# A routed expert layer with a Fourier filter: mirror folds for the filter and the expert weights, border tiles first

### What is the reference?

```python
xn = _layernorm(x)
x1 = ifft(fft(xn) * filt).real                    # 512 -> 512, a symmetric circular filter
bits = (sigmoid(x1 @ W_el + b_el) > 0.5)          # 24 bits, then a small correction
s = x1 + corrected @ W_le + b_le
probs = softmax(xn @ router_w.T)                  # 8 experts
topk_vals, topk_idx = top_k(probs, 2)
topk_w = topk_vals / (topk_vals.sum(-1) + 1e-6)
combined = expert_weights[topk_idx] applied to xn # 512 x 512 each
g = silu(sum(topk_w * (combined + topk_vals)))
out = x + s * g
```

### What was edited?

The filter is symmetric, so a half of a row folded onto its mirror image splits it again: the two halves of 256 become four quarters of 128, and each of the four filter blocks is now a 128-wide product (before, the first two were 128 wide, the last two 256). The input fold therefore works on two sides of 256 with reversed reads, and the result is unfolded with reversed writes. The expert weights are folded in the same way: their rows are reordered in memory outside the kernel, and each expert has two more additions and all four parts the same scale. The residuals of four experts are made by TensorE (a scaled identity times the weights, minus the high part) and copied out by ScalarE. The tiles are put in another order, those which need an extra sum first; in the first 28 main tiles the extra sum is added as before, in the last 100 there is no load of it, and ScalarE scales the first expert product into `t2`.

```diff
+    ON_PE = 4
+    LOW_BANKS = (1, 3, 4, 2)
...
-            with eng.Fori(XR + 1, MR - 1) as i:
+            with eng.Fori(XR + 1, 2 * XR) as i:
                 for k in range(U):
                     step(i, k)
+            with eng.Fori(2 * XR, MR - 1) as i:
+                for k in range(U):
+                    step(i, k, single=True)
             for k in range(U):
-                step(MR - 1, k, last=True)
+                step(MR - 1, k, last=True, single=True)
...
+                    if not single:
+                        extra_sum(*at(i, k, 2))
...
-                G.tensor_tensor(diff[:, DIFF_AT[e]], w[:, 0:CH], w[:, CH:C], ALU.subtract).then_inc(wdiff_ready, 1)
+                d = diff[:, DIFF_AT[e]]
+                G.tensor_tensor(d, w[:, 0::2], w[:, 1::2], ALU.add).then_inc(wadd_ready, 1)
+                pool.wait_ge(norm_ready, e + 1)
+                G.tensor_tensor(w[:, 1::2], w[:, 0::2], w[:, 1::2], ALU.subtract).then_inc(wdiff_ready, 1)
+                pool.wait_ge(wadd_ready, 1)
+                G.tensor_tensor(quart[:, e, 0], d[:, 0], d[:, 1], ALU.add)
+                G.tensor_tensor(quart[:, e, 1], d[:, 0], d[:, 1], ALU.subtract).then_inc(wadd_ready, 1)
                 pool.wait_ge(wdiff_ready, 1)
-                pool.wait_ge(norm_ready, e + 1)
-                G.tensor_tensor(w[:, 0:CH], w[:, 0:CH], w[:, CH:C], ALU.add).then_inc(wadd_ready, 1)
-                pool.wait_ge(wadd_ready, 1)
-                G.tensor_tensor(quart[:, e, 0], w[:, 0], w[:, 1], ALU.add)
-                G.tensor_tensor(quart[:, e, 1], w[:, 0], w[:, 1], ALU.subtract).then_inc(pool_halves, 1)
+                pool.wait_ge(wadd_ready, 2)
+                G.tensor_tensor(d[:, 0], w[:, 1], w[:, 3], ALU.add)
+                G.tensor_tensor(d[:, 1], w[:, 1], w[:, 3], ALU.subtract).then_inc(pool_halves, 1)
...
+            pool.wait_ge(wpm_ready, NE - 1)
+            pool.wait_ge(wsc_ready, 1)
+            for n in range(ON_PE):
+                G.tensor_scalar(scaled[n], ident[:, :], wscale[:, EXPERT_ORDER[n], 1:2], None, ALU.mult).then_inc(scaled_ready, 1)
+            scatter(R - 2, R % 2)
...
+            def low(n):
+
+                e = EXPERT_ORDER[n]
+                for c in range(C):
+                    act.wait_ge(low_mm, C * n + c + 1)
+                    nc.scalar.activation(w_lo[:, e, c], psum[:, LOW_BANKS[c]], ACT.Copy).then_inc(low_out, 1)
+            for n in range(3):
+                high(EXPERT_ORDER[n])
+            low(0)
+            high(EXPERT_ORDER[3])
+            low(1)
+            for n in range(4, NE - 1):
+                high(EXPERT_ORDER[n])
...
+                if single:
+                    act.wait_ge(coef_picked, 2 * m + 1)
+                    act.wait_ge(z_ready, m - 1)
+                    act.wait_ge(e_done, 2 * m + 1)
+                    nc.scalar.activation(t2[:, b], psum[:, 4 + b], ACT.Copy, scale=cab[:, k, 0:1]).then_inc(t_ready, 1)
                 if not (last and k + 2 >= U):
                     high_part(*at(i, k, 2))
                 act.wait_ge(y_done, m + 1)
                 if not (first_main(i) and k < 2):
                     act.wait_ge(s_ready, m - 1)
-                nc.scalar.activation(ysb2[:, b, Q:E], psum[:, 2 + b, Q:E], ACT.Copy, scale=1.0 / (XS * CS)).then_inc(y_copied, 1)
+                nc.scalar.activation(ysb2[:, b, 0:H], psum[:, 2 + b, H:E], ACT.Copy, scale=1.0 / (XS * CS)).then_inc(y_copied, 1)
...
+            low(2)
+            low(3)
+            high(EXPERT_ORDER[NE - 1])
...
+            dve.wait_ge(c_copied, 2)
+            V.tensor_tensor(cqf[:, 0:2], cf[:, :, 0, 0:Q], cf[:, :, 0, H - 1:Q - 1:-1], ALU.add)
+            link(V.tensor_tensor(cqf[:, 2:C], cf[:, :, 0, 0:Q], cf[:, :, 0, H - 1:Q - 1:-1], ALU.subtract))
             link(V.tensor_scalar(cq_hi[:, :, :], cqf, 0.5, None, ALU.mult))
             V.scalar_tensor_tensor(cq_lo[:, :, :], cqf, 0.5, cq_hi[:, :, :], ALU.mult, ALU.subtract).then_inc(c_lo_ready, 1)
-            dve.wait_ge(c_copied, 2)
-            V.tensor_tensor(c_lo[:, :, :], psum[:, 7].rearrange("p (k h) -> p k h", k=CH), c_hi[:, :, :],
-                            ALU.subtract).then_inc(c_lo_ready, 1)
...
             def low_parts(n):
-                if n + 1 < NE:
-                    low_sums(n + 1)
+                low_sums(n)
...
-                link(V.tensor_tensor(diff[:, DIFF_AT[e]], w[:, 0:CH], w[:, CH:C], ALU.subtract))
+                d = diff[:, DIFF_AT[e]]
+                V.tensor_tensor(d, w[:, 0::2], w[:, 1::2], ALU.add)
                 dve.wait_ge(norm_ready, e + 1)
-                link(V.tensor_tensor(w[:, 0:CH], w[:, 0:CH], w[:, CH:C], ALU.add))
-                V.tensor_tensor(quart[:, e, 0], w[:, 0], w[:, 1], ALU.add)
-                V.tensor_tensor(quart[:, e, 1], w[:, 0], w[:, 1], ALU.subtract).then_inc(wpm_ready, 1)
+                link(V.tensor_tensor(w[:, 1::2], w[:, 0::2], w[:, 1::2], ALU.subtract))
+                V.tensor_tensor(quart[:, e, 0], d[:, 0], d[:, 1], ALU.add)
+                link(V.tensor_tensor(quart[:, e, 1], d[:, 0], d[:, 1], ALU.subtract))
+                V.tensor_tensor(d[:, 0], w[:, 1], w[:, 3], ALU.add)
+                V.tensor_tensor(d[:, 1], w[:, 1], w[:, 3], ALU.subtract).then_inc(wpm_ready, 1)
...
+            V.tensor_reduce(upto_n, up_to, AXX, ALU.add)
+            V.tensor_reduce(shared, to_tile[:, 0, 0:NX], AXX, ALU.max)
+            link(V.tensor_tensor_scan(home, carry_c[:, 1:NQ * TB:TB], opens, -1.0, ALU.mult, ALU.add))
+            V.tensor_tensor(homes, home, own_c, ALU.mult)
+            link(V.scalar_tensor_tensor(apart, lane_c, 1.0, home[:, NQ - 1:NQ], ALU.add, ALU.add))
+            V.tensor_reduce(own_home, homes, AXX, ALU.add)
+            link(V.tensor_tensor(apart, apart, upto_n, ALU.subtract))
+            link(V.scalar_tensor_tensor(gap, upto_n, 1.0, apart, ALU.subtract, ALU.subtract))
+            V.tensor_scalar(to_tile[:, 1, NX:NT], iota_c, own_home, None, ALU.is_equal)
+            link(V.scalar_tensor_tensor(spot, gap, shared, apart, ALU.mult, ALU.add))
+            V.tensor_scalar(to_tile[:, 0, NX:NT], iota_c, spot, None, ALU.is_equal)
...
-            low_sums(0)
...
-                V.tensor_tensor(raw2[:, b, 0:H], x2[:, k, 0:H], x2[:, k, H:E], ALU.add).then_inc(raw_ready, 1)
-                V.tensor_tensor(uv2[:, b, H:E], x2[:, k, 0:H], x2[:, k, H:E], ALU.subtract)
+                after(dve, uv_ready, n)
+                V.scalar_tensor_tensor(sides[:, 0], x2[:, k, 0:H], inf2[:, k, 0:1], x2[:, k, H:E], ALU.subtract, ALU.add)
+                V.tensor_tensor(sides[:, 1], x2[:, k, 0:H], x2[:, k, H:E], ALU.subtract).then_inc(raw_ready, 1)
                 dve.wait_ge(raw_ready, n + 1)
-                V.scalar_tensor_tensor(uv2[:, b, 0:Q], raw2[:, b, 0:Q], inf2[:, k, 0:1], raw2[:, b, Q:H], ALU.subtract, ALU.add)
-                V.tensor_tensor(uv2[:, b, Q:H], raw2[:, b, 0:Q], raw2[:, b, Q:H], ALU.subtract).then_inc(uv_ready, 1)
+                left, right = sides[:, :, 0:Q], sides[:, :, H - 1:Q - 1:-1]
+                V.tensor_tensor(uv2[:, b, 0:H].rearrange("p (s q) -> p s q", s=2), left, right, ALU.add)
+                V.tensor_tensor(uv2[:, b, H:E].rearrange("p (s q) -> p s q", s=2), left, right, ALU.subtract).then_inc(uv_ready, 1)
...
+            def step(i, k, last=False, single=False):
                 m, b = (i - XR) * U + k, k % 2
                 early = first_main(i) and k < 2
                 if early:
                     halves_of(*at(i, k, 2))
                     low_part(*at(i, k, 2))
-                dve.wait_ge(ld_e[k], 16 * (i - XR + 1))
                 dve.wait_ge(coef_picked, 2 * m + 2)
-                dve.wait_ge(e_done, 2 * m + 1)
-                V.scalar_tensor_tensor(t2[:, b], psum[:, 4 + b], cab[:, k, 0:1], ebuf[:, k], ALU.mult,
-                                       ALU.add).then_inc(t_ready, 1)
+                if not single:
+                    dve.wait_ge(ld_e[k], 16 * (i - XR + 1))
+                    dve.wait_ge(e_done, 2 * m + 1)
+                    V.scalar_tensor_tensor(t2[:, b], psum[:, 4 + b], cab[:, k, 0:1], ebuf[:, k], ALU.mult,
+                                           ALU.add).then_inc(t_ready, 1)
                 ahead = not (last and k + 2 >= U) and not early
                 if ahead:
                     halves_of(*at(i, k, 2))
@@ -1259,13 +1310,15 @@
                 if ahead:
                     low_part(*at(i, k, 2))
                 dve.wait_ge(y_copied, m + 1)
-                for part, sign in enumerate((ALU.add, ALU.subtract)):
-                    ins = V.scalar_tensor_tensor(yp2[:, b, part * Q:(part + 1) * Q], psum[:, 2 + b, 0:Q], 1.0 / (XS * CS),
-                                                 ysb2[:, b, Q:H], ALU.mult, sign)
-                ins.then_inc(yp_ready, 1)
+                even, odd = psum[:, 2 + b, 0:H].rearrange("p (s q) -> p s q", s=2), ysb2[:, b, 0:H].rearrange("p (s q) -> p s q", s=2)
+                if not (first_main(i) and k == 0):
```

(91 more changed lines are left out.)

17 lines of the change are left out of this document (4 added, 13 removed).

### What did one profiled run look like?

The page is one execution under the profiler, slowest core; times in us unless marked ns, Lnnn a source line. Parts: engine busy times, 40 slices in busy tenths (PEclk is TensorE's granted clock), DMA queues, the critical chain, the costliest instruction groups (busy, mean ns, idle before and its releaser), DMA issues. The chain is left out here.

```text
span 1209.3 us, 27618 instructions
## 1 busy us (share of the span) xinstructions
PE 1120.9 (93%) x6262; PEld 604.7 (50%) x6263; DVE 1075.0 (89%) x2463; ACT 565.0 (47%) x1415; POOL 818.5 (68%) x706
## 2 busy tenths in 40 slices
PE   5999998626999999999999999999999999999996
PEld 4555555313544455555555555555555555555553
DVE  6799999889876899899999989999999898999985
ACT  5566665454874443443443443344444344434432
POOL 1226656658873777677777777777777777777773
PEclk8999999857999999999999999999999999999998
DMA  8656756013555766666666666666666666666663
GB/s 330 231 196 221 237 163 183 18 40 93 179 172 146 172 174 167 161 175 171 171 174 172 169 166 175 171 168 177 167 168 174 172 170 166 175 171 169 176 165 99
DMA packets 219881, 203.81 MB, mean 169 GB/s; under 512 B 166239, under 2 KB 172815, under 8 KB 215746
## 3 DMA queue, kind: packets, MB, share of 16 engines
q1 hardware_dynamic: 184370, 124.31, 39.6%
q0 software_dynamic: 31248, 76.95, 21.4%
q10 hardware_dynamic: 4224, 2.10, 0.6%
HBM read 120.52 MB, written 45.02 MB: 137 GB/s over the span
## 5 line engine op out<-in xcount | busy, mean ns | idle before, releaser
L1417 PE MATMUL banks<-w_hi,arena 128*128 (+1 forms) x1076 | 409.0, 380 | 4.9 <-DMA arena<-arena 4.1
L1418 PE MATMUL banks<-w_lo,arena 128*128 (+1 forms) x1076 | 408.6, 380 | 0.0
L1419 PE MATMUL banks<-w_hi,arena 128*128 (+1 forms) x1076 | 408.6, 380 | 0.0
L703 ACT ACTIVATE arena<-xbuf,inf 128x512 f16<-128x512 f32 x141 | 101.8, 722 | 397.5 <-DVE xbuf L1218 394.1
L541 POOL DMA_INDIRECT xbuf<-in_L_attn_x,gidx x155 | 181.6, 1171 | 131.1 <-POOL xbuf L563 89.8
L543 POOL DMA_INDIRECT inf<-token_info,gidx x155 | 203.5, 1313 | 52.2 <-issue 50.0
L563 POOL TENSOR_TENSOR xbuf<-xbuf 128x512 f32<-128x512 f32 x128 | 162.6, 1270 | 33.1 <-DVE xbuf L1274 26.6
L519 POOL DMA_INDIRECT pair_tokens<-tok,slot x112 | 111.0, 991 | 101.6 <-DVE slot L1070 69.6
L547 POOL DMA_INDIRECT out<-xbuf,sidx x128 | 144.1, 1126 | 41.3 <-issue 40.7
L1417 PEld LDWEIGHTS banks<-w_hi,arena 128*128 128x128 f16 x1076 | 105.3, 98 | 127.5 <-issue 15.1
L1419 PEld LDWEIGHTS banks<-w_hi,arena 128*128 128x128 f16 x1076 | 105.5, 98 | 123.9 <-issue 0.8
(11 more groups left out here) (299 smaller groups left out, 1812.2 us busy)
## 6 DMA issues: line engine op xcount, KB each, us to landing
xbuf<-in_L_attn_x SPq DMA_DIRECT2D x32, 1024.0 KB, 5.9
arena<-extra_sums SPq DMA_DIRECT2D x128, 256.0 KB, 2.7
arena<-in_L_ffn_expert_weights SPq DMA_DIRECT2D x8, 1024.0 KB, 8.4
extra_sums<-arena SPq DMA_DIRECT2D x28, 256.0 KB, 2.4
xbuf<-in_L_attn_x,gidx POOLq DMA_INDIRECT x155, 3.5
inf<-token_info,gidx POOLq DMA_INDIRECT x155, 2.6
token_info<-info ACTq DMA_DIRECT2D x8, 256.0 KB, 5.2
arena<-arena SPq DMA_TRANSPOSE x128
```

The source lines that it names most:

```text
L703: nc.scalar.activation(hi4[ring(i, k)], uv2[:, b], ACT.Copy, scale=inf2[:, k, 1:2]).then_inc(hi_ready, 1)
L1417: mm(ps, hi[:, c], wh, start=(c == 0), stop=False)
L1418: mm(ps, hi[:, c], wl, start=False, stop=False)
L1419: end = mm(ps, lo[:, c], wh, start=False, stop=(c == C - 1))
```

### How long did it take before?

| what | value |
|---|---|
| median of 3 runs | 1216.42 us (1213.96 to 1218.57) |
| profiled execution, own time | 1211.15 us |
| its span | 1209.3 us, 27618 instructions |
| TensorE (PE) busy | 1120.9 us, 93% |
| VectorE (DVE) busy | 1075.0 us, 89% |
| GpSimd (POOL) busy | 818.5 us, 68% |
| ScalarE (ACT) busy | 565.0 us, 47% |
| VectorE busy between 100 and 200 us | 98.27 us |
| the same for TensorE, and its granted clock | 90.90 us, 0.98 |
| busy between 600 and 800 us: PE, DVE, ACT, POOL | 199.92, 182.05, 83.06, 150.05 us |
| granted clock there; between 200 and 300 us | 1.00; 0.74 |

### What happened to the run time?

Change in run time: +3.6%.

The changed kernel took 1258.39 us (median, 1256.74 to 1262.08) against 1214.23 us of the kernel before beside it: slower by the ratio 1.0365, interval 1.0346 to 1.0383. The prediction was 1227 us, range 1205 to 1246 us: right in the direction, much too small in the size, and outside the range.

What follows compares the result with a forecast made beforehand. The main stage was taken as bound by TensorE, with almost no room on GpSimd behind it, the first stage by VectorE. 1216.4 - 4 + 4 + 9.7 + 2 gave about 1228 us; stated 1227 us, 80% range 1205 to 1246 us.

Steps and rivals of the forecast that it cites:

- the main stage at no change: Filter-and-expert stage, 128 tiles: 4 us gained in 100 single tiles against 4 us lost in 28 border tiles.
- border tiles: 28 main tiles that keep the operation on VectorE: a loss of 0.15 us each, 4 us.
- single tiles: 100 main tiles where ScalarE takes over a 0.75 us operation: a gain of 0.04 us each, 4 us.
- TensorE's saving: Main tiles: halved filter products free 0.3 to 0.39 us of TensorE each, 40 to 50 us in all; hardly any arrives.
- TensorE's new pace: Opposite case: GpSimd's issue times shrink, VectorE isn't blocked longer, single tiles take 6.2 us, total near 1203 us; faster 0.27.
- GpSimd would be the floor: Main tiles: GpSimd's four instructions and gaps fill 501 of 500 us, so the period can fall by about 0.05 us.
- most of the removed scaling would come back as blocked time: Single tiles: the 0.75 us operation stood before VectorE's blocked addition, so most of it should return as a longer block.
- The first stage: Bound by VectorE, 98% busy: seven experts get two more 128x512 additions each, at 692 ns 9.7 us in all.
- The stretch between the first stage and the main tiles: VectorE loses about 9 us of residual work, but two experts' residuals precede the first extra tile; net 2 us lost.

### Why the loss was foreseen, and why it was four times as large

**The main cause.** The mirror folds lengthen VectorE's serial work in each main tile so much that VectorE replaces TensorE as the engine that sets the pace: the main stage went from 818.2 to 851.2 us, 33.0 of the 44.6 us by which the span grew. With the new tile order and ScalarE's scaling but without the folds the kernel took 1216.85 us (ratio 1.0011, 0.9996 to 1.0025), and with one fold operation of 0.3 us cut short the changed kernel fell from 1258.4 to 1233.3 us. With GpSimd's gather of the routing rows left out, 21.2 of the 33.0 us remained: this is VectorE's own part, and the other 11.8 us come with the gather. The direction was forecast right for another reason: the forecast put the main stage at no change (4 us lost in the 28 border tiles, which come first and still need VectorE to add an extra sum; 4 us won in the 100 single tiles, in which ScalarE scales the first product instead), and its whole loss of some 11 us lay ahead of it.

**That TensorE's saving would hardly arrive: right.** The filter's products now run at 56 ns from start to start, and TensorE then stands still: between 600 and 1100 us it waited 23.0 us for turned inputs, where it had not waited at all. A tile takes 6.64 us or more, not the 6.2 us that the forecast gave as TensorE's new pace (the 0.3 to 0.39 us that it took off 6.41 us would make it 6.0 to 6.1).

**That GpSimd would be the floor, just under the old pace: wrong, the step that failed.** The prediction added up GpSimd's four instructions and their gaps to 6.4 us, put a single tile there (0.04 us gained), and never added up VectorE's path, though it had its parts. GpSimd's gather of the routing rows shrank by itself from 1315 to 1120 ns, and GpSimd waited for VectorE (35 us in 500 us). With the gather of the routing rows put directly behind the addition, GpSimd's four instructions and their gaps took only 5.3 us of a tile and it waited 102 us in 500 for VectorE, yet a single tile stayed at 6.65 us. So that they filled 501 of 500 us before was no sign of a floor at 6.4 us: their measured times stretch and shrink with the order and the pace. Whether GpSimd would hold up a faster kernel is open: with one fold operation cut short single tiles took 6.51 us, and it was full again (4.7 us of waiting ahead of the addition in 500).

The sum that was needed, for a single tile and with no gather late: VectorE's four mirror operations take 425 + 417 + 417 + 413 ns where 339 + 278 + 2 x 285 ns stood, 0.49 us more; its first two operations of a tile, with the time for which GpSimd's addition blocks them, take 726 + 1206 ns where 1056 + 411 stood, 0.47 us more; the wait for ScalarE's high part rose from 1.9 to 12.4 us in 500 us, 0.14 us a tile; the removed scaling gives back 0.70 us, and 16 us in 500, 0.21 us a tile, of waits for TensorE and ScalarE vanish. That is 0.49 + 0.47 + 0.14 - 0.70 - 0.21 = 0.19 us more, an estimate, as neighbouring operations overlap by up to 0.1 us. Measured in the kernel without the gather of the routing rows: 6.58 us, 0.14 us over the old 6.44 us.

**That most of the removed scaling would come back as blocked time: right in kind, about half of it did.** Of the 0.70 us taken off VectorE 0.33 us came back: the time for which GpSimd's addition blocks VectorE's first operations of a tile grew from 0.64 us (1056 ns where 411 are needed) to about 0.97 us (908 + 958 ns where some 480 + 420 are needed). Without the folds 0.40 us came back so, and the rest as waiting. The timeline of the changed kernel shows it:

```profile
709.08 0.48 DVE L1263 SCALAR_TENSOR_TENSOR xbuf<-xbuf,inf 128x256 f32<-128x256 f32 x1
...
709.34 1.34 POOL L582 TENSOR_TENSOR xbuf<-xbuf 128x512 f32<-128x512 f32 x1 [0.98 <-DVE xbuf L1327]
...
709.47 1.49 DVE L1264 TENSOR_TENSOR xbuf<-xbuf 128x256 f32<-128x256 f32 x1
```

VectorE's second operation ends at 710.96, 0.28 us after GpSimd's addition, instead of taking 0.42 us. The Trainium skill, "SBUF — State Buffer", section "Who interferes with whom", says that a VectorE instruction with two SBUF inputs contends with a GpSimd instruction that reads SBUF, and that this contention is an exclusive lock. The trace agrees for VectorE, whose second operation ends only after the addition; the addition, which began 0.22 us before the first operation ended, took 1.34 us where it takes 1.26 in the last tiles, with no fold beside it. That the block alone costs time was not isolated: the one run that moved the addition away from the fold made the way from the last product to the fold 2.1 us longer and took 1379.8 us.

**Not in the prediction: the gather's loop.** Taking the scaling off VectorE lets the fold start 0.7 us earlier after the last product, and then the rows are often not there yet: with the scaling moved but no folds VectorE already waited 16.2 us in 500 for them, where it had waited 3.4 us. From the last product of a tile over GpSimd's addition and two gathers to the fold that uses them it is 6.85 us, from that fold to the last product of its step 6.50 us, and this circle spans two tiles. (That half the sum is near the measured 6.66 us is so by definition and no evidence.) Without the second gather single tiles took 6.58 us, 0.09 us less, border tiles 0.13 us less and the main stage 11.8 us less, of which only 4 us reached the kernel's time, as GpSimd's closing instruction took 6.6 us longer for a reason that the profile doesn't name. With 0.3 us cut from a fold, border tiles gained 0.30 us and single tiles 0.16 us, half of it, while VectorE's waits for the gather rose from 14.0 to 20.8 us. That fits the circle, but GpSimd had no time to spare in that run either, so which of the two held back the other half stays open.

**The border tiles: right in sign, a third of the size.** They were put at 0.15 us slower and lost 0.46 us each (6.47 to 6.93 us), 12.8 us instead of 4. These 28 tiles keep the scaling on VectorE, so the folds' 0.49 us come nearly in full. The prediction counted 0.5 us of folds and gave no reason why only 0.15 us should arrive; VectorE's idle time could not swallow the rest, as it hardly shrinks: between 400 and 500 us VectorE was busy for 90.6 us before and for 92.1 us after.

**The first stage, in which the expert weights are folded: right.** 9.7 us were forecast for fourteen additions of 0.69 us. The stretch before the main tiles grew by 11.6 us, and with these additions cut short the whole was 8.7 us faster and the routing stretch, which finds the tokens of each tile, ended 7.5 us earlier; up to some 3 us of such a difference can be spread between profiled executions.

**The stretch between the first stage and the main tiles: 2 us lost were forecast, right within the spread and partly by luck.** The end of the routing stretch comes 13.1 us later, the first expert product of the extra stage 16.7 us (294.0 us for 277.3), the first main tile 11.6 us. The forecast had the residuals of two experts made ahead of the first extra tile; the code has TensorE make those of all four, and those of the last two take it from 277.0 to 287.7 us. VectorE, with four experts less to do, may be what makes up for it; no run shows that.

### What carries over to other kernels?

When a change shortens the engine that sets the pace, add up the whole serial path of every other engine in that stage, its blocked time and the waits that return each tile included, and take the largest; here VectorE was busy for 5.85 of a tile's 6.43 us, most of the rest were waits inside its chain, and it got 0.5 us of folds, so little could be won. That an engine's instructions fill a tile doesn't make it a floor: GpSimd's filled 6.4 us here and took 5.3 us in another order. An operation taken off an engine counts only if what follows it can start earlier: look whether it stood in front of a block or of a transfer. Look also for circles of dependences that span two tiles, as what is cut from a part of one returns half at most; and test them by changing one part, since two lengths that close a circle add up to the measured interval by definition.

### What did the runs show of the hardware?

- A `scalar_tensor_tensor` with both inputs in SBUF is blocked by GpSimd's addition like a `tensor_tensor`: one of 0.48 us took 1.35 and 1.47 us. One with a PSUM input is not: the 128x512 scaling in the kernel before ran from 699.71 us beside an addition that began at 699.85, and over 78 of them it took 743 to 752 ns.
- Reversed reads and writes in rows of 128 elements cost VectorE next to nothing: 425 and 417 ns (reads) and 413 ns (writes) where forward operations of the same 128x256 size take 411 to 421 ns.
- At a granted clock of 1.00, 128-wide products followed each other every 56 ns, 256-wide ones every 110 ns, each with its own weight load.
- GpSimd's gather starts 0.87 us after the addition that it waits for, but 0.30 us behind another gather. Put first after a wait for VectorE, it started up to 3.2 us late, which the profile ascribes to nothing; this stays open.
- The time of one gather is not fixed: the same gather of the routing rows took 1315 ns in the kernel before, 1120 ns in the changed one, 1332 ns with a fold operation cut short and 1028 ns directly behind the addition.
